# A graph layer on one core: the products of h with W_hh move from the sort stage into the gather stage

**Profile.** How to read it: one execution, slowest core, us unless ns; L and a number is a source line. 1 busy time by engine, 2 the same in 40 slices (tenths; PEclk the granted TensorE clock), 3 DMA queues, 4 the chain that set the end, 5 groups by cost and what they waited for, 6 DMA issues and landing times.

```text
span 1008.0 us, 21302 instructions
## 1 busy us (share of the span) xinstructions
PE 906.0 (90%) x5539; PEld 697.2 (69%) x5562; DVE 721.8 (72%) x2218; ACT 510.4 (51%) x1314; POOL 683.2 (68%) x719
## 2 busy tenths in 40 slices
PE   5689999999999986999899989999989999988995
PEld 3466666656666656888787878888878887874553
DVE  7866666646666635877777777777777777766998
ACT  1145555555555543655555555555555555543543
POOL 7446666655666656777777777777777777762877
PEclk9569999999999997999999999999999999998998
DMA  9636666656666558655555555555556555474883
GB/s 300 195 109 203 193 197 205 206 176 198 194 207 195 162 172 243 195 160 158 160 160 160 159 158 159 159 159 160 160 158 162 159 159 159 136 90 128 239 229 115
DMA packets 118668, 176.24 MB, mean 175 GB/s; under 512 B 15184, under 2 KB 88208, under 8 KB 118560
## 3 DMA queue, kind: packets, MB, share of 16 engines
q0 software_dynamic: 33216, 90.48, 31.0%
q1 hardware_dynamic: 80848, 79.98, 28.3%
q10 hardware_dynamic: 4496, 4.47, 1.4%
HBM read 117.62 MB, written 57.23 MB: 173 GB/s over the span
## 4 chain that ended last, share of the span: by engine, by line
PE 29%; DVE 20%; DMA 18%; POOL 14%; issue 13%; ACT 4%; DVEq 2%; ACTq 0%; SPq 0%; POOLq 0%
DMA arena<-q_table,didx 16%; POOL arena L459 14%; PE bank L1064 10%; PE bank L1091 6%; DVE arena_r L603 3%; DVE arena L747 3%; DVE arena_r L611 2%; DVE xs L756 2%; DVE arena L804 2%; PE bank L1155 2%; ACT arena_r L844 2%; PE bank L1092 2%; PE bank L1083 2%; DVE arena L797 1%; DVEq L756 1%
## 5 line engine op out<-in xcount | busy, mean ns | idle before, releaser
L459 POOL DMA_INDIRECT arena<-q_table,didx x416 | 394.8, 949 | 130.3 <-issue 107.6
L445 POOL DMA_INDIRECT sorted_rows<-arena,dest_i x196 | 199.7, 1019 | 138.9 <-ACT arena L851 99.2
L919 ACT ACTIVATE arena<-arena 128x256 f32<-128x256 f32 x416 | 173.8, 418 | 235.3 <-DVE arena L747 235.3
L1155 PE MATMUL bank<-arena,arena_r 128*128 128x257 f32 x832 | 256.2, 390 | 40.5 <-ACT arena L919 36.6
L747 DVE TENSOR_TENSOR arena<-bank,arena 128x256 f32<-128x256 f32 x416 | 174.7, 420 | 116.9 <-DMA arena<-q_table,didx 101.1
L603 DVE TENSOR_SCALAR arena_r<-lane_code,code 128x336 fp32r<-128x336 f32 x392 | 136.3, 394 | 80.7 <-PE bank L1064 80.5
L756 DVE TENSOR_TENSOR xs<-xs,bank 128x257 f32 x416 | 173.6, 417 | 10.0 <-issue 3.3
L1138 PE MATMUL bank<-ident_r,arena_r 128*128 128x128 f32 x416 | 166.9, 401 | 12.3 <-DVE arena_r L741 12.3
L1064 PE MATMUL bank<-arena_r 128*112 128x130 f32 x1176 | 157.7, 276 | 17.6 <-DVE arena_r L603 15.7
L1155 PEld LDWEIGHTS bank<-arena,arena_r 128*128 128x128 f32 x832 | 126.8, 189 | 56.5 <-ACT arena L919 55.3
L1064 PEld LDWEIGHTS bank<-arena_r 128*112 128x112 f32 x1176 | 135.1, 185 | 40.2 <-issue 16.0
(11 more groups left out here) (186 smaller groups left out, 1142.0 us busy)
## 6 DMA issues: line engine op xcount, KB each, us to landing
arena_r<-sorted_rows SPq DMA_DIRECT2D x104, 260.0 KB
spill<-room SPq DMA_DIRECT2D x25, 512.0 KB, 3.4
arena<-in_ea SPq DMA_DIRECT2D x24, 512.0 KB, 4.3
arena<-q_table,didx POOLq DMA_INDIRECT x416
room<-spill SPq DMA_DIRECT2D x13, 512.0 KB, 3.9
arena<-spill SPq DMA_DIRECT2D x12, 512.0 KB, 3.9
xs<-in_x ACTq DMA_DIRECT2D x1, 3200.0 KB, 24.1
q_table<-q_tmp SPq DMA_DIRECT2D x25, 128.0 KB, 4.4
```

The costliest lines, as they stand in the source:

```text
L445: pool.indirect_dma_start(out=sorted_rows, out_offset=bass.IndirectOffsetOnAxis(ap=dest_i[:, kc, c:c + 1], axis=0), in_=rowout[0:LN, s % 8 ...
L459: pool.indirect_dma_start(out=gath[:, t % NG, :], out_offset=None, in_=q_table, in_offset=bass.IndirectOffsetOnAxis(ap=didx[:, t % SR:t % ...
L919: A.activation(m_t[:, t % 4, 0:H], pre[:, t % 4, :], ACT.Relu).then_inc(m_ready, 1)
L1155: T.matmul(ps_seg[t % 2][:, 0:SW], oh[:, t % 8, :].bitcast(F32), m_t[:, t % 4, :], start=True, stop=True).then_inc(seg_psum, 1)
```

**Timings so far.**

| | before |
|---|---|
| median of three runs | 1009.54 us |
| profiled execution: its own time, its span | 1009.73 us, 1008.0 us |
| busy: TensorE, VectorE, ScalarE, GpSimd | 906.0, 721.8, 510.4, 683.2 us |
| sort stage | about 36 to 375 us of the span |
| gather stage | about 381 to 906 us of the span |
| TensorE busy in 100 to 200, 500 to 600 us | 96.1%, 92.1% |
| GpSimd busy in 100 to 200, 500 to 600 us | 63.9%, 75.6% |
| mean granted TensorE clock | 0.964 |

**Reference program.**

```python
h = relu(layernorm(x))                                   # 3125 x 256
msg = relu(concat(h[src], h[dst], ea) @ W1.T + b1) @ W2.T + b2
agg = segment_sum(msg, src, 3125)
gx = agg @ W_ih.T + b_ih;  gh = h @ W_hh.T + b_hh        # 3125 x 768 each
r = sigmoid(gx_r + gh_r); z = sigmoid(gx_z + gh_z)
n = tanh(gx_n + r * gh_n)
out = x + (1 - z) * n + z * h
```

**Patch.** The products of a node block with W_hh (768 columns, before in two parts of 512 and 256 between superchunks of the sort) are made in three pieces of 256 columns. The 75 pieces stand in the gather stage, one after every fifth tile from tile 3 on, in one PSUM bank that the transposes gave up: `ps_tr` has one bank instead of two. The transposed h of each block is written to a new DRAM table in the sort stage and read back in the gather stage; h itself goes to `spill` in the sort stage, its products in the gather stage. The sort alternates over four PSUM banks instead of two. In the setup, the counting of the edges is interleaved with the folding of W2 into W_ih, and the folding of b2 comes after it.

```diff
+        hT_table = nc.dram_tensor("hT_table", [P, NB, H], F32, kind="Internal").ap()
-        ps_tr, ps_pre, ps_seg = bank[0:2], bank[2:6], bank[6:8]
+        ps_sort = bank[2:6]
+        ps_tr, ps_gh, ps_pre, ps_seg = bank[0], bank[1], bank[2:6], bank[6:8]
+        PIECES = 3 * NB
+        def piece_tile(q):
+            return 3 + 5 * q
...
 # SyncE, sort stage: what is stored of a block
+                sp.wait_ge(h_ready, b + 1)
+                sp.dma_start(spill_v[:, b, G3:GW], h_tmp[:, b % 2, :]).then_inc(h_stored[b % 2], 16)
+                sp.wait_ge(hT_ready, b + 1)
+                sp.dma_start(hT_table[:, b, :], hT[:, b % 2, :, :].rearrange("p c n -> p (c n)")
+                             ).then_inc(hT_stored[b % 2], 16)
...
-                sp.wait_ge(gh_ready, 2 * b + 2)
-                sp.wait_ge(h_ready, b + 1)
-                sp.dma_start(spill_v[:, b, :], g_tmp[:, b % 2, :]).then_inc(g_stored[b % 2], 16)
...
 # SyncE, gather stage
+            def load_hT(b):
+                if b >= 2:
+                    sp.wait_ge(gh_psum, 3 * (b - 1))
+                sp.dma_start(hT_in[:, b % 2, :, :].rearrange("p c n -> p (c n)"), hT_table[:, b, :]
+                             ).then_inc(hT_loaded[b % 2], 16)
+            def store_gates(b):
+                sp.wait_ge(gh_ready, 3 * b + 3)
+                sp.dma_start(spill_v[:, b, 0:G3], g_out[:, b % 2, :]).then_inc(g_stored[b % 2], 16)
...
 # ScalarE
-                A.activation(rowout[0:LN, s % 8, :], bank[4 + s % 2][0:LN, 0:GR * ROW], ACT.Copy
+                A.activation(rowout[0:LN, s % 8, :], ps_sort[s % 4][0:LN, 0:GR * ROW], ACT.Copy
...
-            def move_gh(b, part):
-                lo, n = ((0, 512), (512, 256))[part]
-                act.wait_ge(gh_psum, 2 * b + part + 1)
-                A.activation(g_tmp[:, b % 2, lo:lo + n], bank[2 + part][:, 0:n], ACT.Copy).then_inc(gh_ready, 1)
+            def move_gh(q):
+                b, part = q // 3, q % 3
+                act.wait_ge(gh_psum, q + 1)
+                if part == 0 and b >= 2:
+                    act.wait_ge(g_stored[b % 2], 16 * (b // 2))
+                A.activation(g_out[:, b % 2, part * H:(part + 1) * H], ps_gh[:, 0:H], ACT.Copy).then_inc(gh_ready, 1)
...
                     copy_transposed(t + RA)
                 if t + TA < NT:
                     relu(t + TA)
+                for q in range(PIECES):
+                    if t == piece_tile(q) + 1:
+                        move_gh(q)
...
 # TensorE, setup
+            for g in range(7):
+                count(g)
+                if g == 1:
+                    pe.wait_ge(wc_in, 32)
+                    fold_weights(0)
+                if g == 3:
+                    fold_weights(1)
...
 # TensorE, sort stage
-                if s >= 2:
-                    pe.wait_ge(sorted_moved, s - 1)
+                if s >= 4:
+                    pe.wait_ge(sorted_moved, s - 3)
...
-            def gh(b, part):
-                lo, n = ((0, 512), (512, 256))[part]
-                if b > 0:
-                    pe.wait_ge(gh_ready, 2 * b)
+            def hidden(q):
+                b, part = q // 3, q % 3
+                lo = part * H
+                if part == 0:
+                    pe.wait_ge(hT_loaded[b % 2], 16 * (b // 2 + 1))
+                if q > 0:
+                    pe.wait_ge(gh_ready, q)
                 for c in range(2):
-                    T.matmul(bank[2 + part][:, 0:n], hT[:, c, :], whh_s[:, c, lo:lo + n], start=(c == 0), stop=False)
-                T.matmul(bank[2 + part][:, 0:n], ones_r[:, :], brow[:, H + lo:H + lo + n], start=False, stop=True
+                    T.matmul(ps_gh[:, 0:H], hT_in[:, b % 2, c, :], whh_s[:, c, lo:lo + H], start=(c == 0), stop=False)
+                T.matmul(ps_gh[:, 0:H], ones_r[:, :], brow[:, H + lo:2 * H + lo], start=False, stop=True
                          ).then_inc(gh_psum, 1)
...
 # TensorE, gather stage
-                if t >= 2:
-                    pe.wait_ge(tT_ready, t - 1)
+                if t >= 1:
+                    pe.wait_ge(tT_ready, t)
...
                 node_sums(t)
+                for q in range(PIECES):
+                    if t == piece_tile(q):
+                        hidden(q)
```

More of the change, by code:

```diff
@@ L107, in gnn_layer @@
         whh_s = room[:, 1024:2560].rearrange("p (c n) -> p c n", c=2)
-        g_tmp = room[:, 2560:2560 + 2 * GW].rearrange("p (r n) -> p r n", r=2)
+        h_tmp = room[:, 2560:2560 + 2 * H].rearrange("p (r n) -> p r n", r=2)
+        hT = room[:, 3072:3072 + 2 * H].rearrange("p (r c n) -> p r c n", r=2, c=2)
+        blk, rank_f = room[:, 4096:4096 + P], room[:, 4096 + P:4096 + 2 * P]
+        hT_in = room[:, 0:2 * H].rearrange("p (r c n) -> p r c n", r=2, c=2)
+        g_out = room[:, 3072:3072 + 2 * G3].rearrange("p (r n) -> p r n", r=2)
         w2_s = room[:, 3584:4096].rearrange("p (c n) -> p c n", c=2)
@@ L143, in gnn_layer @@
         packing = sb("packing", [1, WORDS * PACK])
+        blk_row = sb("blk_row", [1, NT])
         didx = sb("didx", [P, SR], I32)
@@ L155, in gnn_layer @@
         zero_rows = p_tab[:, NB * 2 * H - ZR * ROW:NB * 2 * H]
-        hT = sb("hT", [P, 2, P])
         q_tmp = sb("q_tmp", [P, H])
-        blk, rank_f = hT[:, 0, :], hT[:, 1, :]
         same_bin, before_stream = q_tmp[:, 0:P], q_tmp[:, P:2 * P]
@@ L187, in gnn_layer @@
         gath = cut(0, NG, H)
-        m_t = cut(8256, 4, SW)
-        pre = cut(9284, 4, H)
+        m_t = cut(8448, 4, SW)
+        pre = cut(9476, 4, H)
         oh = cut(0, 8, P, of=arena_r)
@@ L207, in gnn_layer @@
         wc_in, node_w_in, w1c_in, bias_in = sem("wc_in"), sem("node_w_in"), sem("w1c_in"), sem("bias_in")
+        b2_in, blk_read = sem("b2_in"), sem("blk_read")
+        h_stored, hT_stored = [[sem(f"{n}_stored{r}") for r in range(2)] for n in ("h", "hT")]
+        hT_loaded = [sem(f"hT_loaded{r}") for r in range(2)]
         zeros_made, spare_cleared, tails_cleared = sem("zeros_made"), sem("spare_cleared"), sem("tails_cleared")
@@ L275, in steps_of @@
             if len(nodes) == 2:
-                return [(nodes[0], 0, 1, 2, 3), (nodes[1], 4, 5, 6, 7)]
-            where = (2, 3, 5, 6) if kc == 1 else (0, 1, 4, 5) if kc + 1 < NCH else (0, 1, 2, 3)
-            return [(b, *where) for b in nodes]
+                return [(nodes[0], 0, 1), (nodes[1], 4, 5)]
+            return [(b, 2, 3) if kc == 1 else (b, 0, 1) for b in nodes]
+        PIECES = 3 * NB
+        def piece_tile(q):
+            return 3 + 5 * q
         def is_int(v, low):
@@ L336, in load_gates @@
                              ).then_inc(gu_loaded[r], 16)
+            def load_hT(b):
[6 more added lines that the diff above has]
+                sp.dma_start(spill_v[:, b, 0:G3], g_out[:, b % 2, :]).then_inc(g_stored[b % 2], 16)
+            for r in range(2):
+                sp.wait_ge(hT_stored[r], 16 * len(range(r, NB, 2)))
+                sp.wait_ge(h_stored[r], 16 * len(range(r, NB, 2)))
+            sp.wait_ge(pq_psum, NB)
             for t in range(0, SR, GRP):
                 load_group(t)
-            sp.wait_ge(g_stored[0], 16 * (NB - NB // 2))
-            sp.wait_ge(g_stored[1], 16 * (NB // 2))
-            sp.wait_ge(gh_psum, 2 * NB)
+                if t < 2 * GRP:
+                    load_hT(t // GRP)
             for t in range(SR, NT, GRP):
                 load_group(t)
[L346 to L349, removed]
+                for b in range(NB):
+                    if t - SR < piece_tile(3 * b + 2) + 4 <= t - SR + GRP:
+                        if b == UB:
+                            for r in range(2):
+                                sp.wait_ge(g_stored[r], 16 * (UB // 2))
+                            for r in range(3, UB):
+                                load_gates(r, r)
+                        store_gates(b)
+                        if b + 2 < NB:
+                            load_hT(b + 2)
+            sp.wait_ge(gh_psum, PIECES)
+            for r in range(2):
+                sp.wait_ge(g_stored[r], 16 * len(range(r, NB, 2)))
+            for r in range(3):
+                load_gates(r, r)
+                load_x(r, r)
             def serve_block(b, j):
@@ L364, in _ @@
             sp.wait_ge(s_added, NT)
-            for b in range(3, UB):
-                load_gates(b, b)
             for j in range(UB):
@@ L667, in tables @@
                 dve.wait_ge(packing_set, 3)
-                dve.wait_ge(blk_psum, 1)
-                link(V.scalar_tensor_tensor(out=packing[:, 0:NT], in0=bank[3][0:1, 0:NT], scalar=-1.0,
+                dve.wait_ge(blk_read, 1)
+                link(V.scalar_tensor_tensor(out=packing[:, 0:NT], in0=blk_row[:, :], scalar=-1.0,
                                             in1=packing[:, 0:NT], op0=ALU.add, op1=ALU.mult))
@@ L685, in _ @@
             begin(0, 1)
+            dve.wait_ge(blk_psum, 1)
+            V.tensor_copy(blk_row[:, :], bank[3][0:1, 0:NT]).then_inc(blk_read, 1)
             encode(0)
@@ L717, in _ @@
```

(86 more changed lines are left out.)

**Estimate beforehand.** The prediction had TensorE, VectorE and GpSimd close together in the sort stage and TensorE pacing the gather stage. From 1009.5 us, 66 less, 57 more and 2 less gave 998 us, range 974 to 1026.

**Outcome.** The kernel now needs 3.9% more time.

The changed kernel takes 1049.77 us (median of four runs, 1047.69 to 1051.94) against 1009.38 us: ratio 1.0388, 95% interval 1.0331 to 1.0444. It is slower. The profiled execution took 1051.67 us, with a span of 1049.6 us.

A forecast was written before the change was run, and what follows sets the result against it.

The forecast's parts named there:

- 66 us less in the sort stage: Sort stage: 96.2 us of products and bias rows leave TensorE, giving a stage of about 272 us, 66 us less.
- 57 us more in the gather stage: Gather stage: 46 us more from TensorE becoming the pace, plus 11 us allowed for the single transpose bank.
- 2 us less in the setup: Setup: may save 1 to 2 us, as the counting no longer stands behind the folding of the weights.
- GpSimd's 196 scatters at 1.3 us each: Sort stage: 1.02 us a scatter and about 0.3 us between two, 258 us if nothing else holds them.
- 14 us for waits between the engines: Sort stage: TensorE, VectorE and GpSimd lie close and wait now and then, so about 272 us is expected, not 258.
- TensorE becomes the pace: Gather stage: five tiles with a piece take TensorE 6.88 us instead of GpSimd's 6.27, 46 us more.
- 6.88 us for five tiles with a piece: Gather stage: TensorE's time at 1.10 us a tile plus 1.38 us for a piece, against GpSimd's 6.27 us.
- The 11 us for the single transpose bank: Gather stage: a transpose waits for the copy out of the one bank, 0.15 us per five tiles, 11 us.
- The strongest way to the other side: Gather stage: copy loop and extra ScalarE copies stretch five tiles to 7.4 us, adding 85 us, ending at 1026; slower 0.28.
- the update stage stayed: Update stage: expected to stay as it was, with no term in the sum.

**Why the prediction was wrong.**

The prediction was 998 us, from 66 us less in the sort stage, 57 us more in the gather stage and 2 us less in the setup. The measured 1049.8 us lie outside its range. The main cause: the products cost far more where they went than where they had been. In the gather stage they made TensorE the pace and cost 63 us: with them left out of the pieces, the stage took 529.0 us instead of 592.3. In the sort stage they had cost 14 us, for 75 us of busy matmuls: with nothing but them left out, the kernel before took 994.8 us instead of 1008.8, while TensorE's granted clock fell and the matmuls that stayed took longer.

1. **The sort stage, 66 us less expected, 22 measured: the step that failed.** It took 96 us of products and bias rows out of TensorE's work at the rates of before, priced GpSimd's 196 scatters at 1.3 us each (258 us), and allowed 14 us for waits between the engines: 272 us.

   - *The clock.* The prediction kept the rates of before, and with them the clock. TensorE's granted clock in 100 to 300 us fell from 1.00 to 0.80 in the changed kernel, and to 0.77 in the kernel before with nothing but the products left out. In that kernel 75 us of busy products were gone, and the sort matmuls and the products with W1 took 61 us more (184.6 instead of 157.7 us, 85.3 instead of 51.4). So the products had been keeping the clock up for the other matmuls of the stage. Adding 192 unread matmuls to the changed kernel's sort stage brought the clock back to 0.97 and made the kernel 8 us faster; 384 of them brought it to 1.00 and made it 13.5 us faster. As the added matmuls take time too, the clock is at least 10 to 14 us of the 44 that were missing in the stage.
   - *The pace of the scatters.* With the clock held up by 192 or 384 added matmuls, the last scatter was issued at 341 and 338 us (351 in the changed kernel, 374 before), and at 342 us with 384 added and half of the products with W1 left out. So then it was not the amount of TensorE's work that set the length. A scatter came every 1.5 us (132 scatters in 200 us), not every 1.3. The 1.3 are 1.02 us of a scatter and a gap of 0.3; but in the kernel before 122.9 us of idle time stood before 184 scatters, 0.67 us each, and 86.3 us of that ended with ScalarE's moves. With 384 added matmuls GpSimd still waited 32 us of 200 us for these moves. These waits were sized too small; as far as the views of waits tell, they are what is left of the 44, some 30 us. That they come of the round of sort matmuls, moves, scatter landings and buffers is read too; no experiment tried it, and which link holds the round is open.

   Of the 22 us that the stage did gain, leaving out the products alone gave about 13 (in the kernel before, the last scatter then came 12.8 us earlier); the rest would be the share of the bias rows, the four banks, the stores and the setup, which no run takes apart.

2. **The gather stage, 57 us more expected, 64.7 measured.** That TensorE becomes the pace was right: it waited under 3 us in 480. The size was somewhat off. TensorE was expected to take 6.88 us for five tiles with a piece, 1.10 us a tile and 1.38 us for the piece. A piece took 1.48 us, and 333 tiles in 480 us give 7.21 us for five tiles with a piece; less the piece that is 1.15 us a tile. The 11 us for the single transpose bank were wrong: without the pieces' products, but with the single bank, the copies and the new transfers, the stage took 529.0 us, 1.4 us more than before, and with the products TensorE's matmuls waited under 3 us in 480 for the copy out of that bank.

3. **The strongest way to the other side** was named as the loop through the single transpose bank, which would stretch five tiles to 7.4 us and end at 1026 us. The 7.2 us came about, by TensorE's own work and not by that loop; the kernel ended higher than 1026 us because the sort stage gave less.

4. **The setup** gave about 1 us (the first scatter was issued at 40.6 us, 41.8 before), and the update stage stayed, as expected.

On the clock, the Trainium skill says (TensorE: Matmul & The Clock Gate, the section "A second HAM failure mode: psum-queue depth-cycling") that short idles between groups of matmuls can let the clock go back and forth between its two levels. This trace agrees that it goes back and forth: 0.50 in 183 to 188 us, 1.00 in 189 to 194 us. Whether the idles or the short matmuls of the sort bring it down, no run here tells apart.

**What to carry to other kernels.**

Time that matmuls take is not time that their removal gives back: look whether they are what keeps the granted clock at 1.00 in that stage, and price the rest of the stage at the lower clock as well. Before moving work out of a stage, find the engine that would hold it next, with its waits and not only its own busy time; here the 1.3 us that were counted for each of GpSimd's scatters were in fact 1.5. And slack between two paces is used up quickly: at 1.25 us a tile for GpSimd's gathers and 1.10 for TensorE, the gather stage had 0.75 us in five tiles for a piece of 1.48 us.

**What the runs showed of the hardware.**

The clock of a TensorE that looks busy can fall: in 100 to 300 us of the changed kernel it was 93.6% busy at a mean granted clock of 0.80. Stretches of 1 us of the changed kernel (length, TensorE's busy us, granted clock, DMA share, GB/s) around one fall and one rise:

```profile
178.00:179.00 1.00, 1.00 (x11) 1.00 0.96 358
179.00:180.00 1.00, 0.38 (x5) 1.00 1.11 398
180.00:181.00 1.00, 1.00 (x9) 1.00 0.82 273
181.00:182.00 1.00, 0.96 (x8) 0.63 0.60 186
182.00:183.00 1.00, 1.00 (x7) 0.50 0.43 123
...
187.00:188.00 1.00, 1.00 (x3) 0.50 0.47 126
188.00:189.00 1.00, 1.00 (x9) 0.96 0.96 116
```

Ahead of the fall to 1.2 GHz TensorE ran the short sort matmuls, with one wait of 0.62 us; the rise to 2.4 GHz came right behind the 3.72 us of the four products of h with W1, back to back. And more work made a stage shorter: with two unread 512-column matmuls for each superchunk, 384 in all, the sort stage ended 13.7 us earlier than without them.
